# Distance matrix in four quarters stored plainly and loaded with a skewed address, its batches staggered over the engines, and exit scans in three runs

## What was changed

The rows are made in quarters of 64 from both ends, the two sides of a batch side by side on 128 partitions, so that one quarter of a batch is one 128 x 512 product. The quarter is stored as it is, rows in reverse order, at a row pitch of 8 x 512 + 160 elements; the load of 16 steps takes its skew from the address and cuts it into runs of 32 elements. The PE transposes and their copies into `laid` are gone. The roots come from a reciprocal square root with one refinement of three VectorE passes. Batches pass through the engines one behind the other. The quarters 1 to 3 are made during the walk. The exits are found in runs of 96, 112 and 78 steps. Index tables (`number`) and the zeroing of buffers are moved or cut down.

```diff
-PAD = 32
+PAD = 30
+Q = 4
+ROWS = HALF // Q
...
 PIECES = -(-STEPS // PIECE)
-RUNS = ((0, 80), (80, 80), (160, 64), (224, STEPS - 224))
-LONG = 80
+RUNS = ((0, 96), (96, 112), (208, STEPS - 208))
...
-SOON = 2 * PIECE
+PITCH = BD * S + 160
+LANE = LAG * PITCH + W
+BEHIND = HALF + PAD - 1
...
+def distance_matmuls(nc, h, q, b, out, done):
+
+    for kc in range(KC):
+        nc.tensor.matmul(out, h["CT"][:, q, kc, b, :], h["XT"][:, kc, b, :], start=(kc == 0), stop=False)
+    for t in range(ST):
+        last = nc.tensor.matmul(out[:, t * P:(t + 1) * P], h["bb"][:, b * ST + t:b * ST + t + 1].to_broadcast([P, P]), h["ident"][:, :],
+                                start=False, stop=(t == ST - 1))
+    last.then_inc(done, 1)
+
+
+def squared_distances(nc, h, q, b, bank, done):
+
+    for side in range(SIDES):
+        here = slice(side * ROWS, (side + 1) * ROWS)
+        src = bank[here, :]
+        nc.scalar.activation(h["d2"][here, b, :], src[:, ::-1] if side else src, ACT.Relu, bias=h["aa"][here, q * B + b:q * B + b + 1]).then_inc(done, 1)
+
+
+def refine(nc, h, step, b, done):
+
+    r, d, y = h["root"][:, b, :], h["d2"][:, b, :], h["y"][:, b, :]
+    if step == 0:
+        ins = nc.vector.tensor_tensor(out=r, in0=d, in1=y, op=ALU.mult)
+    elif step == 1:
+        ins = nc.vector.scalar_tensor_tensor(out=y, in0=r, scalar=-0.5, in1=y, op0=ALU.mult, op1=ALU.mult)
+    else:
+        ins = nc.vector.scalar_tensor_tensor(out=r, in0=y, scalar=1.5, in1=r, op0=ALU.add, op1=ALU.mult)
+    ins.then_inc(done, 1)
+
+
+def distance_rows(h, bd, i, dims):
+    return bass.AP(h["dd"].tensor, h["dd"].offset + (BEHIND - i) * PITCH + bd * NK * LANE, dims + [[1, S]])
+
+
+def store_distances(engine, h, q, b, stored):
+
+    rows = distance_rows(h, b * SIDES, (q + 1) * ROWS - 1, [[NK * LANE, SIDES], [PITCH, ROWS]])
+    engine.dma_start(rows, h["root"][:, b, :]).then_inc(stored, 16)
+
+
+def load_distances(engine, h, i, n, lanes, landed):
+
+    skewed = bass.AP(h["dd"].tensor, h["dd"].offset + (BEHIND - (i * PIECE + n - 1)) * PITCH + lanes.start * LANE,
+                     [[LANE, lanes.stop - lanes.start], [PITCH, n], [1, W]])
+    engine.dma_start(h["dist"][lanes, i % DBUFS, 0:n, 1:ROW], skewed).then_inc(landed, 16)
 
 
...
+            x = h["x"].rearrange("b (t p) d -> p (b t) d", p=P)
+                sp.dma_start(X[:, tiles, :], x[:, tiles, :]).then_inc(x_in[b], 16)
+                if b == 1:
+                    sp.dma_start(CT[:, 0, :, :, :], h["in_CT"][:, 0, :, :, :]).then_inc(ct_in, 16)
+            for i in (-1, HALF + PAD - 1):
+                sp.dma_start(distance_rows(h, 0, i, [[PITCH, PAD], [NK * LANE, BD]]), zero[:, :].unsqueeze(1).to_broadcast([PAD, BD, S])).then_inc(pad_out, 16)
+            sp.dma_start(CT[:, 1:Q, :, :, :], h["in_CT"][:, 1:Q, :, :, :]).then_inc(h["ct_rest"], 16)
+            for b in range(B):
+                sp.wait_ge(newton, 3 * (b + 1))
+                store_distances(sp, h, 0, b, h["stored"][b])
+                if b < B - 1:
+                    sp.wait_ge(h["stored"][b], 16)
+                    load_distances(sp, h, 0, PIECE, slice(b * SIDES * NK, (b + 1) * SIDES * NK), h["dist_in"][0])
...
+            def inverse(b):
+                tiles = slice(b * ST, (b + 1) * ST)
+                act.wait_ge(var_ready, b + 1)
+                nc.scalar.activation(sd[:, 1, tiles], sd[:, 0, tiles], ACT.Abs_reciprocal_sqrt).then_inc(inverse_ready, 1)
+
+            def normalize(b):
+                act.wait_ge(scale_ready, b + 1)
+                for t in range(b * ST, (b + 1) * ST):
+                    nc.scalar.activation(XN[:, t, :], X[:, t, :], ACT.Identity, scale=sd[:, 3, t:t + 1], bias=sd[:, 4, t:t + 1]).then_inc(xn_ready, 1)
+
+            def turned(b):
+                act.wait_ge(x_T, KC * b + 1)
+                nc.scalar.activation(XT[:, 0, b, :], bank[4 + KC * (b % 2)][:, :], ACT.Copy, scale=-2.0).then_inc(x_TeA, 1)
+
+            def inverses(b):
+                act.wait_ge(d_done, b + 1)
+                act.wait_ge(aa_ready, b + 1)
+                squared_distances(nc, h, 0, b, bank[b], d_evac)
+                act.wait_ge(d_evac, SIDES * (b + 1))
+                nc.scalar.activation(y[:, b, :], d2[:, b, :], ACT.Abs_reciprocal_sqrt, bias=h["tiny"][:, :]).then_inc(y_ready, 1)
+
+            def squares(b):
+                if b == 0:
+                    act.wait_ge(ct_in, 16)
+                nc.scalar.activation(sq[:, :, b, :], CT[:, 0, :, b, :], ACT.Square).then_inc(squared, 1)
+
+            def sums(b):
+                act.wait_ge(aa_done, b + 1)
+                nc.scalar.activation(aa[:, b:b + 1], bank[3][:, b:b + 1], ACT.Copy).then_inc(aa_ready, 1)
+
+            act.wait_ge(tiny_ready, 2)
+            nc.scalar.activation(warm[:, :], h["tiny"][:, :], ACT.Abs_reciprocal_sqrt)
+            inverse(0)
+            normalize(0)
             squares(0)
+            inverse(1)
+            turned(0)
+            sums(0)
+            normalize(1)
             squares(1)
+            inverse(2)
+            normalize(2)
+            squares(2)
+            inverse(3)
+            turned(1)
+            sums(1)
+            normalize(3)
+            squares(3)
+            inverses(0)
+            turned(2)
+            sums(2)
+            inverses(1)
+            turned(3)
+            sums(3)
+            inverses(2)
+            inverses(3)
 
...
+            def distances(b):
+                pe.wait_ge(x_TeA, b + 1)
+                pe.wait_ge(x_TeD, b + 1)
+                pe.wait_ge(bb_ready, b + 1)
+                if b == B - 1:
+                    pe.wait_ge(aa_ready, B)
+                distance_matmuls(nc, h, 0, b, bank[b], d_done)
...
-        skew = bass.AP(dd.tensor, dd.offset, [[NK * DROWS * ROW, BD], [(DROWS - LAG) * ROW, NK], [1, DROWS * ROW]])
-        BEGIN = (98, 178, 242)
-        LAY = {4: range(0, NTG // 2), 5: range(NTG // 2, NTG)}
+        BEGIN = (110, 222)
+        ALONE = 16
+        LATER = {1: (2, 0), 2: (2, 1), 3: (2, 2), 4: (2, 3), 5: (3, 0), 6: (3, 1), 7: (3, 2), 8: (3, 3)}
+        REFINE = {1: 30, 2: 92, 3: 156}
-        quarter = lambda i: slice(i * BD // 2, (i + 1) * BD // 2)
-            for i in range(LOADS):
-                n = length(i)
-                if i == 0:
-                    sp.wait_ge(laid_out[0], 16)
-                if i == SOON // PIECE:
-                    sp.wait_ge(laid_out[1], 16)
-                if i == P // PIECE:
-                    sp.wait_ge(laid_out[2], 16)
-                if i == (P + SOON) // PIECE:
-                    sp.wait_ge(laid_out[3], 16)
+            sp.wait_ge(h["stored"][B - 1], 16)
+            load_distances(sp, h, 0, PIECE, slice((B - 1) * SIDES * NK, P), dist_in[0])
+            for i in range(1, PIECES):
+                q = i * PIECE // ROWS
+                if 0 < q < Q and i * PIECE % ROWS == 0:
+                    for b in range(B):
+                        sp.wait_ge(newton, 3 * (B * (q - 1) + b + 1))
+                        store_distances(sp, h, q, b, stored[q])
+                    sp.wait_ge(stored[q], 16 * B)
-                sp.dma_start(dist[:, i % DBUFS, 0:n * ROW], skew[:, :, (PAD + i * PIECE) * ROW:(PAD + i * PIECE + n) * ROW]).then_inc(dist_in[i % DBUFS], 16)
+                load_distances(sp, h, i, length(i), slice(0, P), dist_in[i % DBUFS])
...
-                    nc.vector.tensor_tensor(out=square[:, b, :], in0=square[:, b, :], in1=half_inv[:, x % 4, :], op=ALU.mult).then_inc(scaled, 1)
+            def correct(q, x):
+
+                b, step = divmod(x, 3)
+                n = 3 * B * (q - 1)
+                if step == 0:
+                    dve.wait_ge(y_ready, B * (q - 1) + b + 1)
+                    if q > 1:
+                        dve.wait_ge(stored[q - 1], 16 * B)
+                    else:
+                        dve.wait_ge(h["stored"][b], 16)
                 else:
```

More of the change, by code:

```diff
@@ L70, in distance_transposes @@
[L70 to L81, removed]
@@ L95, in prepare_distances @@
         X, ident = h["X"], h["ident"]
-        C = sb("C_early", [P, NT, D])
         XN = sb("XN", [P, NT, D])
         CT, XT = h["CT"], h["XT"]
[L100 to L103, removed]
+        sq = sb("squares", [P, KC, B, P])
@@ L104, in prepare_distances @@
+        ones, warm = sb("ones", [P, 1]), sb("warm", [P, 1])
         bnst = sb("bnst", [P, NT, 6])
         mv = sb("mv", [P, NT, 2])
-        sd = sb("sd", [P, 4, NT])
-        aa, bbrow, ones, lnhalf = h["aa"], h["bbrow"], h["ones_row"], h["lnhalf"]
-        d2, root, laid = h["d2"], h["root"], h["laid"]
+        sd = sb("sd", [P, 6, NT])
+        aa, bb = h["aa"], h["bb"]
+        y, d2 = h["y"], h["d2"]
         bcol = sb("bcol", [P, 1])
-        pidx = sb("pidx", [P, 4], I32)
-        at = sb("at_lane", [P, 6])
@@ L139, in _ @@
             sp.wait_ge(zero_ready, 1)
[L140 to L145, removed]
@@ L151, in _ @@
```

(273 more changed lines are left out.)

159 lines of the change are left out of this document (48 added, 111 removed).

## The computation

```python
def _align_one(small, large):                 # small: context (512 x 256), large: layernorm(x) (512 x 256), 4 batches
    D = sqrt(max(|small|^2 + |large|^2 - 2 small @ large.T, 0))        # 512 x 512 distances
    R = dtw_cost(D)                           # R[i,j] = D[i,j] + min(R[i-1,j], R[i,j-1], R[i-1,j-1])
    i_idx, j_idx, valid = backtrack(R)        # from the last corner to the first
    return zeros.at[j_idx].add(small[i_idx])  # context rows summed along the path
x = x + tanh(g_xattn) * vmap(_align_one)(ctx, _layernorm(x))
x = x + tanh(g_ffn) * ffn(_layernorm(x))      # 16 experts, capacity 256, plus a shared expert
```

## Where the time went without the edit

| | us |
|---|---|
| median of 3 runs | 828.73 (828.03 to 829.56) |
| profiled execution, device time | 829.13 |
| its span | 827.3 |
| first scan of the walk starts | 94.21 |
| last scan of the walk starts | 281.0 |
| `trace_path` starts on VectorE | 311.27 |
| busy: PE, VectorE, ScalarE | 641.7, 641.8, 348.1 |

### Profiler output for the unedited kernel

How to read it: one execution, slowest core, us unless ns; L and a number is a source line. 1 busy time by engine, 2 the same in 40 slices (tenths; PEclk the granted TensorE clock), 3 DMA queues, 4 the chain that set the end, 5 groups by cost and what they waited for, 6 DMA issues and landing times. The chain is left out here.

```text
span 827.3 us, 10745 instructions
## 1 busy us (share of the span) xinstructions
PE 641.7 (78%) x3430; PEld 462.2 (56%) x3430; DVE 641.8 (78%) x2496; ACT 348.1 (42%) x527; POOL 115.5 (14%) x100
## 2 busy tenths in 40 slices
PE   1896856666666703843999986999999999999993
PEld 1333212332222201443656554999999999999993
DVE  8538599999999998859677851678788788778771
ACT  0437755542223304501311100566666666566651
POOL 5000500000000000001000010122333322222321
PEclk9997787988888955967999999999999999999997
DMA  9000411041000006040430001466666655566321
GB/s 346 11 1 0 157 27 28 0 157 27 27 25 0 0 0 254 1 185 1 115 146 26 27 19 57 182 196 231 228 232 209 200 189 185 185 212 233 119 22 18
DMA packets 28872, 88.56 MB, mean 107 GB/s; under 512 B 5392, under 2 KB 17936, under 8 KB 21776
## 3 DMA queue, kind: packets, MB, share of 16 engines
q1 hardware_dynamic: 22384, 77.06, 25.1%
q0 software_dynamic: 6144, 8.65, 5.5%
q10 hardware_dynamic: 288, 2.16, 0.7%
HBM read 73.92 MB, written 13.94 MB: 106 GB/s over the span
## 5 line engine op out<-in xcount | busy, mean ns | idle before, releaser
L1320 PE MATMUL ups<-xgT,wt 128*128 128x256 f32 x768 | 117.9, 290 | 4.8 <-DVE xgT L1400 1.4
L1320 PE MATMUL gps<-xgT,wt 128*128 128x256 f32 x768 | 113.1, 283 | 0.0
L1320 PEld LDWEIGHTS ups<-xgT,wt 128*128 128x128 f32 x768 | 100.8, 191 | 13.2 <-DVE xgT L1400 6.2
L1367 ACT ACTIVATE silE<-gps,bT 128x256 f32<-128x256 f32 x128 | 60.9, 476 | 106.4 <-PE gps L1320 106.4
L1320 PEld LDWEIGHTS gps<-xgT,wt 128*128 128x128 f32 x768 | 101.4, 191 | 0.0
L1327 PE MATMUL ops<-wt,hidE 128*128 128x256 f32 x768 | 97.8, 284 | 0.0
L1408 DVE SCALAR_TENSOR_TENSOR hidden_full<-ups,bT,silE 128x256 f32<-128x256 f32 x128 | 61.7, 482 | 42.6 <-ACT silE L1367 40.2
L1327 PEld LDWEIGHTS ops<-wt,hidE 128*128 128x128 f32 x768 | 93.7, 190 | 0.0
L412 DVE TENSOR_TENSOR_SCAN rows<-upper,entry_ring,dist 128x33 f32<-128x33 f32 x286 | 79.4, 278 | 12.3 <-DMA dist<-distances 7.8
L1293 POOL DMA_INDIRECT out_x<-so,ids x32 | 55.8, 1745 | 207.8 <-DVE so L1426 202.9
L1395 DVE TENSOR_TENSOR wt<-wn,wt 128x1024 fp32r<-128x1024 f32 x48 | 58.0, 1222 | 10.7 <-ACT wt L1356 10.7
(11 more groups left out here) (297 smaller groups left out, 1074.8 us busy)
## 6 DMA issues: line engine op xcount, KB each, us to landing
wn<-w_experts SPq DMA_DIRECT2D x27, 1024.0 KB, 7.1
raw<-w_experts SPq DMA_DIRECT2D x21, 1024.0 KB, 7.1
dist<-distances SPq DMA_DIRECT2D x17, 264.0 KB
X<-x SPq DMA_DIRECT2D x4, 512.0 KB, 6.0
C_early<-in_C SPq DMA_DIRECT2D x1, 2048.0 KB, 12.7
CT<-in_CT SPq DMA_DIRECT2D x1, 2048.0 KB, 17.6
C<-in_C SPq DMA_DIRECT2D x1, 2048.0 KB, 14.0
spanD<-spans SPq DMA_DIRECT2D x1, 2048.0 KB, 7.2
```

Source lines behind the costliest of these rows:

```text
L1320: last = nc.tensor.matmul(ps[ft % 2][:, :], wt[k][:, w, at:at + P], xgT[k][:, x, kc * CAP:(kc + 1) * CAP], start=(kc == 0 and i == 0), sto ...
L1367: nc.scalar.activation(sil[:, ft % 2, :], gps[ft % 2][:, :], ACT.Silu, bias=bT[:, 1, n:n + 1]).then_inc(s_ready, 1)
```

## Forecast, written ahead of the run

Everything up to the first scan was taken as serial, then VectorE as the limit: 828.7 - 50 (earlier first scan) + 8 (refinement) - 6 (exits) + 2 (wider runs, waits, tail order) = 783 us, range 773 to 794.

## Measured

The kernel now needs 1.7% less time.

The changed kernel takes 814.84 us (median of 4, 813.68 to 817.14) against 829.14 us before (median of 4): a ratio of 0.983, 95% interval 0.981 to 0.986. That is 14.3 us, where 46 were forecast, and outside the stated range.

A forecast was written before the change was run, and what follows sets the result against it.

The forecast's parts named there:

- The opening's engines: Ahead of the first scan: statistics by 9 us, ScalarE longest at 21 us, last batch's open chain; its roots at about 36 us.
- Store and load behind the roots at 7 us, first scan at 43 to 44: After the last batch's roots: smaller store and load take 7 us, not 9.3; first scan 50 us earlier.
- What the walk and its exits pay back, +4 us: In the walk and exits, VectorE the limit: +8 us refinement, -6 exits in three runs, +2 other costs.
- +8 for refinement: In the walk: refinement has 36 VectorE passes instead of 24, at 0.68 us each, adding 8 us.
- -6 for three exit runs: Exits in three runs save the fixed parts of 32 pairs, an estimated 0.2 us each: 6 us less.
- +2 for the rest: In the walk and tail: wider runs between steps, waits at the new pieces and tail order add 2 us.
- The slow side, loads cut into 128-byte runs at 0.125 us each: Walk loads of 2,048 skewed runs might take 16 us each, kernel near 864 us; slower overall given chance 0.04.

## Looking back

### Why the prediction went wrong

The forecast was 783 us, with a range of 773 to 794, and the kernel took 814.8 us against 829.1 us before. The main cause of the gap of 31.8 us is one term, the stores of the distances, with 28 us. Their DRAM address pattern is 2 sides x 64 rows, and a DMA whose pattern begins with a 2 moved as if on two of 16 DMA engines (share 0.12, 37 GB/s). Rewritten as one store per side of 64 rows, with the same runs and addresses, the kernel took 786.8 us; with the same split stores written as 2 x 32 it took 820.2 us, and as 4 x 16, 796.9 us.

The Trainium skill, in "DMA: Bandwidth & Descriptors", section "Why a DMA increments its semaphore by 16 and not by 1", says that a DMA "looks at each access pattern's slowest non-size-1 dim" and takes the largest number of engines up to 16 that divides both. By that rule a first dimension of 2 gives two engines, 4 four, and 64 all 16; the shares of 0.12, 0.25 and 0.82 agree.

- **The opening's engines: right in the sum, in part by luck.** The forecast had the last roots of the first quarter ready at 36 us, from 64 rows a side, four staggered batches and ScalarE as the longest engine; they were ready at 34.4 us. Two of ScalarE's terms missed and nearly cancelled: 16 normalisations took 8.3 us where 6.4 were counted, and four squares 1.6 us where 4.0 were.
- **Store and load behind the roots at 7 us, first scan at 43 to 44: the step that failed.** It was taken from the store and load before, 9.3 us from issue to first scan, and made smaller for fewer bytes. Bytes did not set the time: a store of 528 KB had landed in 2.7 us before, and one of 256 KB took 8.0 us. The forecast also put only the last batch's store and load behind the roots, while the queue runs store, wait, load four times in a row; at 8.4 us a round that is 25.6 to 58.7 us, and the first scan came at 60.8 us. That order is the smaller part: with the four stores issued first and the pattern unchanged the kernel took 807.5 us, and with fast stores in the unchanged order the first scan came at 42.4 us, 7.9 us behind the last roots.
- **A second cost of the same cause, not foreseen.** The later quarters' stores are made during the walk, and four of them took 24 us. VectorE waited at the first row of each later quarter, 5.5, 2.0 and 1.4 us, 8.9 us in all; with fast stores none of these waits is left.
- **What the walk and its exits pay back, +4 us: right in sign, too small.** With fast stores the walk took 194.5 us against 186.8 and the exits behind it 31.0 against 30.3: +8.4 us. The forecast was +8 for refinement (36 passes in place of 24), -6 for three exit runs in place of four, at an estimated 0.2 us for each of 32 pairs, with no row behind that figure, and +2 for the rest. The starts of the 286 scans, before and with fast stores, tell how it divides. A step with nothing else in it takes 0.557 us in both. What refinement adds beyond that is 13.1 us for the 24 passes before and about 18.3 for the 36: +5.2. (12 of its steps also hold an exit operation, and their 8.6 us are divided at the rate of the other exit steps; that is an estimate.) What the exits add is 15.0 us for 86 pairs before and about 17.5 for 64 longer ones: +2.5, so the saving of 6 us was not there. A pair adds only 0.17 us to the walk before, though its two instructions last 0.6: between dependent steps much of it is hidden. With the longer runs it adds 0.27 us (its scan has a mean of 0.365 us before, 0.414 after). Behind the walk 16 operations of the join now run alone and VectorE then waits 2.17 us for ScalarE's last marks before 32 pairs of 0.69 us begin.
- **The slow side, loads cut into 128-byte runs at 0.125 us each: did not happen.** Four loads of 256 KB, issued one behind the other, ran at 135 GB/s and landed 5.3 us after their issue (median), where 16 us were feared. At that rate a load of 2,048 runs moves in about 2 us (262,144 bytes / 135 GB/s), which is an estimate of 15 ns for a run on each of 16 engines, not 125.

The sum closes. With the measured walk and exits, first scan at 42.4 instead of 94.2 us: 829.1 - 51.8 + 8.4 = 785.7, and what follows the exits took 1.1 us longer; the kernel with fast stores took 786.8 us, inside the range. The slow stores add 18.4 us ahead of the first scan and 8.9 in the walk, 27.3 us, against a measured difference of 28.1 us between the two kernels.

### What to carry to other kernels

Do not price a store or load by its bytes alone: read the first dimension of its address pattern, and the DMA share of the stretch beside it. Here a share of 0.12 while VectorE waited for a DMA was the sign of a pattern that begins with a 2, and splitting the transfer so that each part begins with its 64 rows changed a few lines and gave 28 us. Splitting alone gave nothing: two stores that each began with a 2 were no faster than one. And when a queue does store, wait, load for several parts, count every round, not the last one.

### What was not expected of the hardware

- The share of the DMA engines at work followed the shape of the pattern, not its size: 256 KB took 8.0 to 9.0 us from issue to the next load at 2 x 64 and 2 x 32 (share 0.12), 5.4 to 5.6 at 4 x 16 (0.25) and 2.9 at 64 rows (0.82).
- Four 256 KB stores at 2 x 64, issued one behind the other, took 24 us, 6 us each, at a share of 0.12 to 0.13 throughout: more stores in flight did not bring more engines. The 8 us of a single one hold about 2 us that overlap, an estimate from the two times.
- Runs of 128 bytes from DRAM moved at 135 GB/s, the mean of 104 to 110 us.
- PE had no matmul from 30.1 to 53.1 us, and its granted clock was 0.50, the 1.2 GHz level, in 45 to 50 us; the four large products of the next quarter's first batch then took 3.76 us, against 1.88 us for the same four one batch later. The slow stores are not to blame for that: with fast stores PE was idle only from 30.2 to 38.6 us, its granted clock in 42 to 46 us was 0.50 too, and the same four products again took 3.76 us.
